# The last gate as exponential, added 1 and reciprocal in place of a tanh, in a four-stage sequence kernel

### What does this kernel compute?

```python
x = _layernorm(x + _L0_attn_ref(x, ...))   # projections, convolution, gates, scan
x = _layernorm(x + _L0_ffn_ref(x, ...))    # product on values rounded to fp8
x = _layernorm(x + _L1_attn_ref(x, ...))   # attention over the 8 sequences
x = _layernorm(x + _L1_ffn_ref(x, ...))

def _reference_tuple_inner(x, W_r, W_k, W_v, mu_r, mu_k):     # the core of _L1_ffn_ref
    x_prev = jnp.concatenate([jnp.zeros((B, 1, C), x.dtype), x[:, :-1, :]], axis=1)
    xr = mu_r * x + (1.0 - mu_r) * x_prev
    xk = mu_k * x + (1.0 - mu_k) * x_prev
    r = jax.nn.sigmoid(jnp.einsum('btc,dc->btd', xr, W_r))
    k = jnp.einsum('btc,dc->btd', xk, W_k)
    k_act = jnp.square(jax.nn.relu(k))
    out = r * jnp.einsum('btc,dc->btd', k_act, W_v)
```

### Which lines change?

The gate becomes 1/(1 + exp(-z)): ScalarE takes the exponential, from the "log" set, and a new VectorE step `invert` adds 1 and takes the reciprocal. `gate_values` becomes a plain product, and the halving of the value weights goes. All the orders (SyncE, TensorE, ScalarE, VectorE) and the order of the PSUM banks are new. ScalarE's order is shown whole for the steps that need a table; of VectorE's, the steps near the gate and the norm.

```diff
             def gate_sigmoid(c):
-                table("tanh")
+                table("log")
                 act.wait_ge(fr_ready, c + 1)
-                nc.scalar.activation(r[c], psum_of("fr", c), ACT.Tanh, scale=0.5).then_inc(r_done, 1)
+                nc.scalar.activation(r[c], psum_of("fr", c), ACT.Exp, scale=-1.0).then_inc(r_done, 1)
...
-            pipeline((keep_x, (0, 1, None, None, None, 3, 7, 8)), (keep_z, (16, 27, 28, 39, 40, 41, 43, 53)),
-                     (conv_silu, (2, 5, 6, 15, 22, 23, 24, 26)), (steps, (10, 13, 18, 19, 32, 34, 35, 47)),
-                     (sigmoid_gates, (4, 9, 12, 17, 29, 30, 38, 49)), (sigmoids, (11, 14, 20, 21, 33, 36, 44, 48)),
-                     (square1, (25, 42, 46, 51, 52, 59, 65, 90)), (inv_std1, (31, 45, 50, 54, 60, 64, 68, 100)),
-                     (inv_std2, (57, 63, 69, 75, 82, 94, 103, 118)),
-                     (softmax_exp, (84, 91, 96, 97, 112, 129, 133, 140)),
-                     (inv_std3, (95, 108, 117, 126, 132, 142, 150, 159)),
-                     (gate_sigmoid, (119, 123, 143, 145, 155, 158, 165, 167)),
-                     (square4, (131, 146, 151, 152, 161, 164, 169, 170)),
-                     (inv_std4, (137, 149, 154, 160, 163, 168, 171, 172)))
+            pipeline((keep_x, (0, 2, None, None, None, 4, 7, 10)), (keep_z, (1, 24, 30, 38, 40, 45, 51, 54)),
+                     (conv_silu, (3, 6, 14, 16, 22, 23, 26, 32)), (steps, (9, 12, 18, 19, 27, 34, 36, 43)),
+                     (sigmoid_gates, (5, 8, 15, 17, 25, 28, 31, 39)), (sigmoids, (11, 13, 20, 21, 29, 35, 42, 50)),
+                     (square1, (33, 41, 44, 49, 57, 59, 63, 85)), (inv_std1, (37, 46, 47, 55, 62, 65, 76, 91)),
+                     (inv_std2, (58, 61, 68, 77, 87, 98, 108, 120)),
+                     (softmax_exp, (84, 90, 93, 101, 117, 124, 138, 144)),
+                     (inv_std3, (95, 110, 116, 121, 132, 139, 148, 157)),
+                     (gate_sigmoid, (112, 127, 133, 145, 151, 156, 161, 166)),
+                     (square4, (125, 143, 155, 160, 163, 167, 168, 170)),
+                     (inv_std4, (136, 153, 158, 162, 165, 169, 171, 172)))
...
             def prepare_late(_):
-                fv = w[:, W_FV:W_FV + P]
-                ts(fv, fv, 0.5, None, ALU.mult)
...
+            def invert(c):
+                dve.wait_ge(r_done, c + 1)
+                ts(r[c], r[c], 1.0, None, ALU.add).then_inc(r_sum, 1)
+                dve.wait_ge(r_sum, c + 1)
+                nc.vector.reciprocal(r[c], r[c]).then_inc(r_inverse, 1)
+
             def gate_values(c):
-                dve.wait_ge(r_done, c + 1)
+                dve.wait_ge(r_inverse, c + 1)
                 dve.wait_ge(fv_ready, c + 1)
-                stt(out=y4[c], in0=r[c], scalar=1.0, in1=psum_of("fv", c), op0=ALU.add, op1=ALU.mult).then_inc(rv_done, 1)
+                tt(y4[c], psum_of("fv", c), r[c], ALU.mult).then_inc(rv_done, 1)
...
-                     (gate_values, (148, 152, 175, 178, 188, 192, 200, 203)),
-                     (sum4, (150, 157, 176, 179, 190, 193, 201, 204)),
-                     (norm4, (182, 191, 196, 202, 205, 206, 207, 208)))
+                     (invert, (139, 160, 165, 181, 189, 196, 202, 208)),
+                     (gate_values, (150, 162, 170, 183, 192, 200, 205, 209)),
+                     (sum4, (151, 164, 174, 185, 198, 204, 207, 210)),
+                     (norm4, (195, 206, 211, 212, 213, 214, 215, 216)))
```

More of the change, by code:

```diff
@@ L224, in build @@
             sem(n) for n in ("diff_done", "xk_done", "xr_done", "fk_ready", "relu_done", "kact_done"))
+        r_sum, r_inverse = sem("r_sum"), sem("r_inverse")
         fr_ready, r_done, fv_ready, rv_done, y4_done, cen_ready, out_done, stored = (
@@ L291, in store @@
                 sp.dma_start(out_t[:, bass.ts(c, CHUNK)], result[c]).then_inc(stored, 16)
[L293 to L302, removed]
+            pipeline((keep_rstd1, (14, 18, 19, 22, None, None, None, None)),
+                     (spread_rstd1, (17, 20, 21, 24, None, None, None, None)),
+                     (keep_rstd2, (23, 26, 28, 30, 32, 35, None, None)),
+                     (spread_rstd2, (25, 27, 29, 31, 33, 37, None, None)),
+                     (keep_rstd3, (34, 38, 40, 42, 44, 47, None, None)),
+                     (spread_rstd3, (36, 39, 41, 43, 45, 49, None, None)),
+                     (keep_rstd4, (46, 50, 51, 55, 56, None, None, None)),
+                     (spread_rstd4, (48, 52, 54, 57, 59, None, None, None)),
+                     (keep_gates, (0, 2, 4, 6, 8, 10, 12, 15)), (spread_gates, (1, 3, 5, 7, 9, 11, 13, 16)),
+                     (store, (53, 58, 60, 61, 62, 63, 64, 65)))
             sp.wait_ge(stored, 16 * CHUNKS)
@@ L310, in mm @@
                 return nc.tensor.matmul(out, lhs_t, rhs, start=first, stop=last, skip_group_check=open_group)
-            BANKS = ("012345601234560123601236013620136201452360145360145360145325601432604324562452156106351035064125"
-                 "0632406140653420653421065324063216420165430214630256342056432064320410160415064356453625")
+            BANKS = ("012345601234560123645012452360123451604235160423516042510465104651465345320530253125061456145042"
+                 "1046023156023156402516403512640351240635420641062406130641302430143213401534053050365321")
             takes = []
@@ L537, in centre4 @@
                 mm(take(("cen", c), out_done, c + 1), centre, y4[c]).then_inc(cen_ready, 1)
[L539 to L552, removed]
@@ new lines, in _ @@
+            pipeline((turn_rows, (0,)), (fold, (5,)), (convolve_x, (None, None, 12, 14, 19, None, None, None)),
+                     (project, (1, 3, None, None, None, 6, 9, 10)), (project_z, (2, 20, 24, 31, 33, 36, 41, 43)),
+                     (prepare, (4,)), (dt_product, (8, 13, 16, 18, 22, 27, 29, 34)),
+                     (gate_means, (7, 11, 15, 17, 21, 23, 25, 32)), (out_proj, (26, 30, 35, 38, 40, 42, 51, 69)),
+                     (var1, (28, 37, 39, 44, 48, 52, 53, 75)), (ffn, (45, 47, 49, 62, 68, 77, 82, 101)),
+                     (var2, (46, 50, 56, 64, 72, 83, 88, 103)), (queries, (57, 59, 65, 74, 84, 98, 104, 109)),
+                     (keys, (54, 58, 66, 73, 86, 95, 108, 113)), (values, (55, 60, 67, 80, 89, 97, 121, 136)),
+                     (scores, (61, 63, 70, 78, 92, 102, 117, 125)), (turn, (71, 81, 87, 90, 112, 120, 128, 137)),
+                     (attend, (76, 85, 91, 94, 115, 124, 132, 140)), (var3, (79, 93, 100, 106, 118, 126, 135, 144)),
+                     (mix_keys, (99, 107, 114, 127, 133, 139, 146, 152)),
+                     (mix_gate, (96, 111, 119, 130, 134, 143, 149, 155)),
+                     (mix_values, (105, 116, 122, 131, 138, 148, 153, 157)),
+                     (centre4, (110, 129, 142, 147, 150, 156, 158, 160)),
+                     (var4, (123, 141, 145, 151, 154, 159, 161, 162)))
@@ L711, in gate_sigmoid @@
             def gate_sigmoid(c):
-                table("tanh")
+                table("log")
                 act.wait_ge(fr_ready, c + 1)
-                nc.scalar.activation(r[c], psum_of("fr", c), ACT.Tanh, scale=0.5).then_inc(r_done, 1)
-            pipeline((keep_x, (0, 1, None, None, None, 3, 7, 8)), (keep_z, (16, 27, 28, 39, 40, 41, 43, 53)),
-                     (conv_silu, (2, 5, 6, 15, 22, 23, 24, 26)), (steps, (10, 13, 18, 19, 32, 34, 35, 47)),
-                     (sigmoid_gates, (4, 9, 12, 17, 29, 30, 38, 49)), (sigmoids, (11, 14, 20, 21, 33, 36, 44, 48)),
-                     (square1, (25, 42, 46, 51, 52, 59, 65, 90)), (inv_std1, (31, 45, 50, 54, 60, 64, 68, 100)),
-                     (rescale, (37, 55, 58, 62, 66, 77, 80, 102)), (square2, (56, 61, 67, 72, 74, 87, 99, 115)),
-                     (inv_std2, (57, 63, 69, 75, 82, 94, 103, 118)),
-                     (keep_queries, (70, 76, 79, 86, 93, 107, 114, 127)),
-                     (keep_keys, (71, 78, 81, 85, 101, 109, 116, 130)),
-                     (keep_values, (73, 83, 89, 106, 120, 125, 135, 141)),
-                     (softmax_exp, (84, 91, 96, 97, 112, 129, 133, 140)),
-                     (keep_turned, (88, 98, 105, 110, 124, 134, 138, 153)),
-                     (square3, (92, 104, 113, 121, 128, 139, 148, 156)),
-                     (inv_std3, (95, 108, 117, 126, 132, 142, 150, 159)),
-                     (relu_squared, (111, 122, 136, 144, 147, 157, 162, 166)),
-                     (gate_sigmoid, (119, 123, 143, 145, 155, 158, 165, 167)),
-                     (square4, (131, 146, 151, 152, 161, 164, 169, 170)),
-                     (inv_std4, (137, 149, 154, 160, 163, 168, 171, 172)))
@@ new lines, in gate_sigmoid @@
+                nc.scalar.activation(r[c], psum_of("fr", c), ACT.Exp, scale=-1.0).then_inc(r_done, 1)
[3 more added lines that the diff above has]
+                     (square1, (33, 41, 44, 49, 57, 59, 63, 85)), (inv_std1, (37, 46, 47, 55, 62, 65, 76, 91)),
```

(34 more changed lines are left out.)

### Where does the old version spend its time?

The page is one execution under the profiler, slowest core; times in us unless marked ns, Lnnn a source line. Parts: engine busy times, 40 slices in busy tenths (PEclk is TensorE's granted clock), DMA queues, the critical chain, the costliest instruction groups (busy, mean ns, idle before and its releaser), DMA issues.

```text
span 218.3 us, 4289 instructions
## 1 busy us (share of the span) xinstructions
PE 205.2 (94%) x1653; PEld 101.5 (46%) x1658; DVE 188.3 (86%) x319; ACT 180.8 (83%) x310; POOL 0.2 (0%) x4
## 2 busy tenths in 40 slices
PE   8999999999999999999987997899999999999981
PEld 8464444444445444334422474456655584543320
DVE  2599999999799999999889999987887789789662
ACT  2647299949899999999879797589789998999984
POOL 0000000000000000000000000000000000000000
PEclk9999999999999999999999999999999999999999
DMA  7950203303001603010431210002101020212353
GB/s 161 312 208 1 86 14 97 97 2 98 2 0 46 196 0 96 1 51 1 146 96 48 53 51 32 19 4 99 42 9 51 3 79 24 96 53 96 113 195 125
DMA packets 17260, 15.86 MB, mean 73 GB/s; under 512 B 3380, under 2 KB 13256, under 8 KB 17240
## 3 DMA queue, kind: packets, MB, share of 16 engines
q1 hardware_dynamic: 16424, 15.38, 22.6%
q10 hardware_dynamic: 816, 0.21, 0.4%
HBM read 13.41 MB, written 2.17 MB: 71 GB/s over the span
## 4 chain that ended last, share of the span: by engine, by line
PE 57%; DVE 20%; ACT 19%; DMA 2%; issue 1%; SPq 0%; DVEq 0%
PE psum L310 57%; ACT silu_z L668 3%; ACT silu_z L666 3%; ACT silu_z L655 3%; DVE c_gate L899 2%; ACT L578 2%; DVE c_gate L904 2%; DMA silu_z<-norm_rows_kept 2%; DVE xconv L887 1%; DVE decay L891 1%; ACT L576 1%; DVE state L846 1%; DVE xconv L873 1%; ACT state L714 1%; DVE state L930 1%
## 5 line engine op out<-in xcount | busy, mean ns | idle before, releaser
L310 PE MATMUL psum<-xconv,comb 128*128 128x512 f32 x64 | 28.9, 599 | 0.0
L310 PE MATMUL psum<-xT,w_in 128*128 128x512 f32 (+1 forms) x56 | 25.0, 582 | 0.0
L823 DVE SCALAR_TENSOR_TENSOR state<-xp,vec,state 128x512 f32<-128x512 f32 x30 | 20.3, 746 | 2.7 <-ACT state L605 2.7
L310 PE MATMUL psum<-silu_z,mean_w 128*32 128x128 f32 (+1 forms) x190 | 20.3, 322 | 2.4 <-ACT silu_z L655 2.2
L310 PE MATMUL psum<-xT,decay 128*128 128x512 f32 x48 | 21.4, 597 | 0.0
L846 DVE TENSOR_TENSOR_SCAN state<-decay,state 128x1040 f32<-128x1040 f32 x8 | 18.6, 2325 | 0.8
L310 PEld LDWEIGHTS psum<-xconv,comb 128*128 128x128 f32 x64 | 11.8, 190 | 14.2 <-issue 14.2
L310 PE MATMUL psum<-state,w 128*128 128x512 f32 x32 | 17.4, 666 | 0.7 <-DVE state L869 0.7
L310 PE MATMUL psum<-c_gate,w 128*128 128x512 f32 x32 | 17.0, 624 | 0.2
L310 PE MATMUL psum<-xconv,w 128*128 128x512 f32 x32 | 16.6, 612 | 0.4 <-DVE xconv L953 0.4
L666 ACT ACTIVATE silu_z<-psum,eps 128x128 f32<-128x128 f32 (+1 forms) x32 | 15.1, 473 | 1.4 <-PE psum L310 1.1
(11 more groups left out here) (121 smaller groups left out, 394.6 us busy)
## 6 DMA issues: line engine op xcount, KB each, us to landing
silu_z<-norm_rows_kept SPq DMA_DIRECT2D x21, 256.0 KB, 3.2
b_gate<-gate_rows_kept SPq DMA_DIRECT2D x8, 256.0 KB, 3.3
c_gate<-gate_rows_kept SPq DMA_DIRECT2D x8, 256.0 KB, 3.8
out_t<-c_gate SPq DMA_DIRECT2D x8, 256.0 KB, 2.0
xT<-x_t SPq DMA_DIRECT2D x1, 1536.0 KB, 9.3
w<-weights SPq DMA_DIRECT2D x1, 576.0 KB, 8.8
w<-weights SPq DMA_DIRECT2D x1, 512.0 KB, 4.5
norm_rows_kept<-silu_z SPq DMA_DIRECT2D x21, 2.0 KB
```

The lines of the kernel that those rows point to most:

```text
L310: return nc.tensor.matmul(out, lhs_t, rhs, start=first, stop=last, skip_group_check=open_group)
L823: stt(out=part, in0=xp[:, at % 2, h, :, tap:tap + SPAN], scalar=vec[:, col:col + 1], in1=part, op0=ALU.mult, op1=ALU.add).then_inc(after, 1)
```

### How fast was the old version?

| | |
|---|---|
| time, median of 3 runs | 219.85 us (219.84 to 220.32) |
| the profiled execution's own time | 220.08 us |
| its span | 218.3 us |
| TensorE busy | 205.2 us (94%) |
| VectorE busy | 188.3 us (86%) |
| ScalarE busy | 180.8 us (83%) |
| granted TensorE clock | full in all 40 slices |
| table loads of ScalarE (lines 562, 572, 574, 576, 578) | 1 + 4 + 6 + 11 + 8 = 30, 1283 ns each |

### What happened to the run time?

The kernel now needs 9.8% more time.

The changed kernel takes 241.28 us (median of 4 runs, 240.6 to 242.88) against 219.88 us for the kernel before: a ratio of 1.0979, with a 95% interval of 1.0947 to 1.1012. It is slower by 21.4 us. The profiled execution has a span of 239.7 us (before: 218.3).

What follows compares the result with a forecast made beforehand. TensorE was taken to bound most of the kernel, busy 205.2 of 218.3 us. At the end 3.8 us of loads go, about 1.1 us of VectorE comes in, 2.7 us gain; 1.6 us off 219.85 gives 218.2 us, between 215.8 and 222.0.

Steps and rivals of the forecast that it cites:

- I price a full one as a plain two-operand pass, 0.69 us: In the new gate on VectorE, each chunk's reciprocal over 512 columns was claimed to take 0.69 us.
- 8.9 us of added VectorE work: Added 1 (0.42 us) and reciprocal (0.69 us), 1.1 us a chunk; mostly behind 140 us, where VectorE has about 18 us idle.
- The rest of the sum: At the end, 3.8 us of loads go, about 1.1 us of VectorE comes in; 1.6 us of the 2.7 us gain kept.
- the loads on the path at the end: Behind about 188 us, three ScalarE table loads of 1.28 us on the chain, 3.8 us together, go.
- the last chunk's 1.1 us of new VectorE work: On the path at the end, only the last chunk's added 1 and reciprocal come in, about 1.1 us.
- a microsecond either way: The new orders may shift the time by another microsecond, faster or slower.
- The count of table loads: ScalarE: eight loads leave the last stage, the first gets two more; net six go, 7.7 us less ScalarE time.
- The way to the other side: Reciprocals of some 4.3 us, 38 us of VectorE against about 18 idle late: near 240 us; slower by over 0.3%, chance 0.28.

Runs made afterwards that it cites:

- the cheap pass: The changed kernel with its new orders, each chunk's reciprocal replaced by a minimum of two 128x512 operands: 218.88 us, ratio 0.9958 to the kernel before.

### Why was the prediction wrong?

The main cause of the measured outcome is the price of VectorE's reciprocal over 128x512: 3.35 us each, 26.8 us for the eight chunks, on an engine that could take in about 8 us of added work behind 159 us and no more. With that instruction alone replaced by a two-operand minimum of 0.69 us, the changed kernel takes 218.88 us instead of 241.28. From 159 us on, where the first of these reciprocals starts, TensorE waits 14.9 us for VectorE steps, against 0.7 us in the kernel before.

- **The step that failed: "I price a full one as a plain two-operand pass, 0.69 us".** The reciprocal takes 3.35 us, 4.9 times that, and the term of the sum that read 8.9 us of added VectorE work is 30.2 us (26.8 + 3.4). The price had been taken from a reciprocal over four columns, 178 ns, beside a plain operation of that size, 171 ns. Both are nearly all fixed cost: at the 6.25 ns a column that the wider ones show, four columns hold 25 ns, and the scatter of small plain operations in the trace of the kernel before is as large (146 to 175 ns between 1 and 16 columns). The row could not tell 1 ns a column from 6. The trace of the kernel before holds these rows too:

```profile
L925 DVE TENSOR_TENSOR xconv<-xconv,inv_sum 128x128 f32<-128x128 f32 x8 | 2.3, 292 | 0.3
...
L789 DVE RECIPROCAL inv_scale<-sc 128x1 f32<-128x1 f32 x1 | 0.2, 155 | 0.0
```

From one column to four the reciprocal gains 23 ns (155 to 178), but a plain operation gains 25 ns (146 to 171), so this pair does not tell them apart either. The Trainium skill, VectorE: DVE Perf Modes, section "First, the fixed hardware budget", says that reciprocal is an iterative divide with a repeat count of 8 on the VectorE pipe. The measured slopes agree that it is no plain pass: 6.25 ns a column against (689 - 292) / 384 = 1.03 ns for the product of two operands, a factor of about 6; 8 as the factor in time would be too high.
- **The rest of the sum came out close, in part by luck.** The forecast was 218.2 us; with a pass of the assumed price the kernel takes 218.88 us, ratio 0.9958 (0.9941 to 0.9974). But two of its terms were off in size. It put the loads on the path at the end at 3.8 us; with eight loads gone and nothing added, the old orders give 0.9924, about 1.7 us. It let only the last chunk's 1.1 us of new VectorE work count; in the old orders the same work at the assumed price costs 3.8 us and turns the gain into a loss (1.0098). Only the new orders, which the forecast left at a microsecond either way, hide that work: there it costs about 0.5 us.
- **One reading of the chain was wrong.** The prediction says that only behind about 188 us the chain of the kernel before runs mostly on ScalarE, with three table loads on it. The same chain runs on ScalarE from 161 to 177 us as well, with two more loads, and so holds 6.4 us of loads. That the loads gave back only 1.7 us shows how little of a load on this chain was time to be won.

```profile
164.99 1.28 ACT L576
...
170.51 1.28 ACT L578
```

- **The count of table loads was right**: 30 before, 24 after, and ScalarE's busy time fell by 6.6 us. That it was worth little fits with TensorE, which was busy for 52.6 of 59.3 us from 159 us on in the kernel before; no run shows this as the reason.
- **The way to the other side was the true one.** It said that the reciprocal could cost eight times a plain pass for each column, and that VectorE's added work would then run over its idle time. Its time, near 240 us, was right within 1.3 us, but by luck, as two errors cancel. It took 4.3 us for a reciprocal (measured 3.35), so 38 us of added work (measured: 30.2 by the rows, while VectorE's busy time, in which instructions that overlap count once, grew by 27.7). And it let about 18 us of idle time absorb it, where VectorE's idle time behind 159 us fell only from 15.3 to 9.0 us.
- **The new orders are no part of the loss.** With the old orders and the new arithmetic the kernel takes 246.33 us, about 5 us more than with the new ones.
- **What stays open:** between the cheap pass and the reciprocal, 21.3 us of VectorE time (26.8 - 5.5) became 22.4 us of the kernel's time. The granted clock of TensorE also fell there, to 0.90 on average behind 159 us (0.98 with the cheap pass), and TensorE was busy 59.5 us instead of 51.9 for the same products. The falls came behind idle time: from 184 us TensorE was busy 1.41 of 4 us at full clock and was granted 0.77 in the 4 us that followed, and from 220 us it was 2.10 of 4 at full clock, then 0.57. So the clock is taken as a consequence of the waits. How much of the last 1.1 us is the clock and how much new waits was not tried apart. Nor was it tried apart how much comes from the gate's own longer way (4.9 us of TensorE's waits are for the gate's product and sum) and how much from other steps that stand behind a reciprocal in VectorE's order (10.0 us of them).

### What carries over to other kernels?

Price an operation by a row of its own kind at two widths, or give the rival price its full chance: a row of a few columns is nearly all fixed cost and says nothing of the slope. Before work is moved to a second engine to spare the first, count how much that engine can take in at the stages where it lands; here it was 8 us of 15 idle, and each microsecond beyond cost about one. Here eight table loads (10.3 us of ScalarE) were worth only 1.7 us, though five loads stood on the chain that ended last: measure what the removal alone gives before paying for it on another engine.

### What did the runs show of the hardware?

- VectorE's reciprocal goes with its columns, at 6.25 ns each between 4 and 512: 155 ns for 1, 178 ns for 4, 1753 ns for 256, 3353 ns for 512. A product of two operands takes 292 ns for 128 columns and about 689 ns for 512, and adding 1 to 512 columns in place 422 ns.
- The granted TensorE clock, full in the kernel before all through, averaged 0.90 behind 159 us in the changed kernel, where TensorE had gaps of 2 to 3 us (59.5 of 80.7 us busy), so part of that time was spent at the lower of its two levels. The products of `xconv` and `w` took 679 ns on average there, against 610 ns before. Not every gap brought a fall: with the cheap pass TensorE was busy 3.09 of 6 us from 108 us on, and the clock stayed full to 126 us.
